# Keeping grids as f32 between two stages of a fused attention and convolution kernel

## What was changed

Grids are f32 in SBUF and in DRAM. Each chunk is written once, by ScalarE for an even chunk and by VectorE for an odd one. The transposes of the first stage take the f32 grid (nine groups of four units for ten groups that ended in a single unit). In DRAM the eight images of a grid position stand beside each other, so the second stage loads a head's grid of one kind with one transfer in place of eight. There the f16 high parts are made by ScalarE for k, v and q while it copies rows of blocks, and the low parts by VectorE for k and by GpSimd for v and q; one copy covers four images and one column shift, where before it covered two images with both parts.

```diff
-PART = 37 * 128
-NG = 10
+NG = 9
+GRIDS = POS * GRID
...
-        G = [sb(f"G{i}", [128, 2 * PART], f16) for i in range(3)]
+        G = [sb(f"G{i}", [128, GRIDS], f32) for i in range(3)]
...
                 def store_grid(b, T):
-                    sp.wait_ge(g_done.sem, g_done.at(b, T * NCH + NCH - 1))
+                    wait_grid(sp, b, T * NCH + NCH - 2)
+                    wait_grid(sp, b, T * NCH + NCH - 1)
                     place = (T % 2) * 2 + T // 2 if T < 4 else T
-                    for part in range(2):
-                        sp.dma_start(dview(K.grids, (b * 6 + place) * (128 * POS * 2 * GRID) + part * GRID,
-                                           (POS * 2 * GRID, 128), (2 * GRID, POS), (1, GRID)),
-                                     view(G[T % 3], part * PART, (GRID, POS), (1, GRID)))\
-                            .then_inc(g_stored[T % 3].sem, 16)
+                    sp.dma_start(dview(K.grids, place * (128 * POS * NB * GRID) + b * GRID,
+                                       (POS * NB * GRID, 128), (NB * GRID, POS), (1, GRID)),
+                                 view(G[T % 3], 0, (GRID, POS), (1, GRID))).then_inc(g_stored[T % 3].sem, 16)
...
-                def split_qkv(b, T, n):
+                def write_grid(b, T, n):
 
                     act.wait_ge(p_full.sem, p_full.at(b, T * NCH + n))
-                    if n == 0:
-                        act.wait_ge(g_stored[T % 3].sem, g_stored[T % 3].at(b, 2 * (T // 3) - 1))
-                        if T < 3:
-                            act.wait_ge(zeroed.sem, zeroed.at(0, 4))
                     if T >= 4:
                         act.wait_ge(qf_done.sem, qf_done.at(b, -1))
                         act.activation(RF[:, T - 4, cols(n)], ps(("p", T, n))[:], ACT.Relu).then_inc(q_relu.sem, 1)
-                    act.activation(view(G[T % 3], grid_offset(n), (GRID, 2), (GW, 16), (1, 16)),
-                                   view(ps(("p", T, n)), 0, (256, 2), (16, 16), (1, 16)), ACT.Copy)\
-                        .then_inc(g_high.sem, 1)
+                    if n == 0:
+                        act.wait_ge(g_stored[T % 3].sem, g_stored[T % 3].at(b, T // 3 - 1))
+                        if T < 3:
+                            act.wait_ge(zeroed.sem, zeroed.at(0, 4))
+                    if n % 2 == 0:
+                        act.activation(view(G[T % 3], grid_offset(n), (GRID, 2), (GW, 16), (1, 16)),
+                                       view(ps(("p", T, n)), 0, (256, 2), (16, 16), (1, 16)), ACT.Copy)\
+                            .then_inc(g_done[0].sem, 1)
...
-                def split_qkv(b, T, n):
-                    dve.wait_ge(g_high.sem, g_high.at(b, T * NCH + n))
-                    off, dims = grid_offset(n), ((GRID, 2), (GW, 16), (1, 16))
-                    nc.vector.tensor_tensor(view(G[T % 3], off + PART, *dims),
-                                            view(ps(("p", T, n)), 0, (256, 2), (16, 16), (1, 16)),
-                                            view(G[T % 3], off, *dims), ALU.subtract).then_inc(g_done.sem, 1)
+                def write_grid(b, T, n):
+                    if n % 2:
+                        dve.wait_ge(p_full.sem, p_full.at(b, T * NCH + n))
+                        if n == 1:
+                            dve.wait_ge(g_stored[T % 3].sem, g_stored[T % 3].at(b, T // 3 - 1))
+                            if T < 3:
+                                dve.wait_ge(zeroed.sem, zeroed.at(0, 4))
+                        if T >= 4:
+                            dve.wait_ge(q_relu.sem, q_relu.at(b, (T - 4) * NCH + n))
+                        nc.vector.tensor_copy(view(G[T % 3], grid_offset(n), (GRID, 2), (GW, 16), (1, 16)),
+                                              view(ps(("p", T, n)), 0, (256, 2), (16, 16), (1, 16)))\
+                            .then_inc(g_done[1].sem, 1)
...
-                    pe.wait_ge(g_done.sem, g_done.at(b, T * NCH + n - 3))
+                    wait_grid(pe, b, T * NCH + n - 3)
...
-                        for u in range(units(g)):
-                            for part in range(2):
-                                ins = nc.tensor.matmul(ps((kind, t, g))[:, u * 128:(u + 1) * 128],
-                                                       view(G[T % 3], part * PART + (4 * g + u) * 128, (1, 128)),
-                                                       K.id16[:], start=part == 0, stop=part == 1)
+                        for u in range(4):
+                            ins = nc.tensor.transpose(ps((kind, t, g))[:, u * 128:(u + 1) * 128],
+                                                      G[T % 3][:, (4 * g + u) * 128:(4 * g + u + 1) * 128], K.id32[:])
...
-        P = [{k: sb(f"P{k}{i}", [128, NB, 2 * GRID], f16) for k in KIND} for i in range(2)]
+        P = [{k: sb(f"P{k}{i}", [128, NB, GRID], f32) for k in KIND} for i in range(2)]
...
-        def rows_of_blocks(kind, odd, m, dx):
-
-            raw = view(P[odd][kind], 2 * m * 2 * GRID + dx, (GRID, 4), (GW, GW), (1, BLOCKS))
-            return view(X[odd][kind], (2 * m * 4 + dx) * SHIFTED, (2 * SHIFTED, 4), (BLOCKS, GW), (1, BLOCKS)), raw
+        def rows_of_blocks(kind, odd, i, part):
+
+            half, dx = i // 2, i % 2
+            return view(X[odd][kind], ((half * 4 * 2 + part) * 2 + dx) * SHIFTED,
+                        (4 * SHIFTED, 4), (BLOCKS, GW), (1, BLOCKS))
+
+        def grid_rows(kind, odd, i):
+            half, dx = i // 2, i % 2
+            return view(P[odd][kind], half * 4 * GRID + dx, (GRID, 4), (GW, GW), (1, BLOCKS))
...
                 def load_grids(odd, h, kind, again=True):
                     if again:
-                        sp.wait_ge(dense[kind].sem, dense[kind].at(h - 2, 2 * PAIRS - 1))
-                    for b in range(NB):
-                        sp.dma_start(P[odd][kind][:, b, :],
-                                     dview(K.grids, (KIND[kind] * HEADS + h) * (D * POS * 2 * GRID)
-                                           + b * (6 * 128 * POS * 2 * GRID),
-                                           (2 * GRID, POS), (POS * 2 * GRID, D), (1, 2 * GRID)))                            .then_inc(p_in[odd][kind].sem, 16)
+                        sp.wait_ge(split[kind].sem, split[kind].at(h - 2, 3))
+                    sp.dma_start(P[odd][kind][:], dview(K.grids, (KIND[kind] * HEADS + h) * (D * POS * NB * GRID),
+                                                        (NB * GRID, POS), (POS * NB * GRID, D), (1, NB * GRID)))\
+                        .then_inc(p_in[odd][kind].sem, 16)
...
-                def lay_dense(odd, use, former, h):
-                    pool.wait_ge(p_in[odd]["v"].sem, p_in[odd]["v"].at(use, NB - 1))
-                    pool.wait_ge(full["v"].sem, full["v"].at(former, PAIRS - 1))
-                    pool.wait_ge(gated.sem, gated.at(h, -1))
-                    pool.tensor_tensor(gate[:, 1:2], gate[:, 0:1], gate[:, 0:1], ALU.add).then_inc(gated.sem, 1)
-                    for m in range(PAIRS):
-                        for dx in range(2):
-                            dst, raw = rows_of_blocks("v", odd, m, dx)
-                            pool.tensor_copy(dst, raw).then_inc(dense["v"].sem, 1)
+
+                def rows_low(kind, odd, h):
+                    for i in range(4):
+                        pool.wait_ge(dense[kind].sem, dense[kind].at(h, i))
+                        pool.tensor_tensor(rows_of_blocks(kind, odd, i, 1), grid_rows(kind, odd, i),
+                                           rows_of_blocks(kind, odd, i, 0), ALU.subtract).then_inc(split[kind].sem, 1)
 
                 def body(pool, hp, odd, h, following):
                     if following:
-                        lay_dense(1 - odd, hp + odd, h - 1, h + 1)
-
-                lay_dense(0, 0, -1, 0)
+                        rows_low("v", 1 - odd, h + 1)
+                        rows_low("q", 1 - odd, h + 1)
+
+                rows_low("v", 0, 0)
+                rows_low("q", 0, 0)
                 heads(pool, body)
 
             @block.scalar
             def _(act):
-                def lay_dense(odd, use, former, m):
-                    if m == 0:
-                        act.wait_ge(p_in[odd]["k"].sem, p_in[odd]["k"].at(use, NB - 1))
-                        act.wait_ge(full["k"].sem, full["k"].at(former, PAIRS - 1))
-                    for dx in range(2):
-                        dst, raw = rows_of_blocks("k", odd, m, dx)
-                        act.activation(dst, raw, ACT.Copy).then_inc(dense["k"].sem, 1)
+                def rows_high(kind, odd, use, former):
+                    act.wait_ge(p_in[odd][kind].sem, p_in[odd][kind].at(use, 0))
+                    act.wait_ge(full[kind].sem, full[kind].at(former, PAIRS - 1))
+                    for i in range(4):
+                        act.activation(rows_of_blocks(kind, odd, i, 0), grid_rows(kind, odd, i), ACT.Copy)\
+                            .then_inc(dense[kind].sem, 1)
...
+                        if following and m < 3:
```

(79 more changed lines are left out.)

2 lines of the change are left out of this document (removed).

## What the kernel has to compute

```python
qkv = conv1x1(group_norm(x), w_qkv)                  # 768 channels
agg = conv1x1_grouped(depthwise_conv5x5(qkv, w_dw), w_pw)   # 96 groups
q, k, v = split(concat(qkv, agg))                    # 64 heads of 8 channels
kv = relu(k).T @ [v, 1]
out = relu(q) @ kv
x = x + conv1x1(out[..., :-1] / (out[..., -1:] + EPS), w_proj)
x = x + quantised_conv3x3(group_norm(x), weight) + bias
```

## Baseline

| | before |
|---|---|
| time, median of 3 runs | 3404.47 us (3398.29 to 3412.2) |
| profiled execution: its own time, its span | 3382.42 us, 3380.6 us |
| PE busy | 3098.5 us (92%) |
| DVE, ACT, POOL busy | 2043.3, 1377.6, 989.0 us |
| mean granted TensorE clock | 0.962 |
| stage 1, about 0 to 1290 us: DMA share in 400 to 1220 us | 0.80 |
| stage 2, in 1300 to 2400 us: PE busy, DMA share | 1031.65 of 1100 us, 0.58 |

### Profiler output for the unedited kernel

The page is one execution under the profiler, slowest core; times in us unless marked ns, Lnnn a source line. Parts: engine busy times, 40 slices in busy tenths (PEclk is TensorE's granted clock), DMA queues, the critical chain, the costliest instruction groups (busy, mean ns, idle before and its releaser), DMA issues. The chain is left out here.

```text
span 3380.6 us, 78561 instructions
## 1 busy us (share of the span) xinstructions
PE 3098.5 (92%) x29456; PEld 2115.3 (63%) x29456; DVE 2043.3 (60%) x3811; ACT 1377.6 (41%) x2193; POOL 989.0 (29%) x881
## 2 busy tenths in 40 slices
PE   3888989998999996899999999999986999999999
PEld 1555556555565664788787888887873555555554
DVE  7766667676676663444444444444437887777873
ACT  3637364655556553344444444444423222222220
POOL 5032222213130403323222222222225444443430
PEclk9999999999999998999999999999987999999999
DMA  6877878787888686565555565555523344333331
GB/s 186 173 195 138 209 136 214 151 179 166 173 177 172 156 142 191 148 160 154 143 154 154 143 159 148 144 155 153 145 81 108 105 138 138 131 132 115 129 114 69
DMA packets 505863, 505.14 MB, mean 149 GB/s; under 512 B 32049, under 2 KB 412081, under 8 KB 505521
## 3 DMA queue, kind: packets, MB, share of 16 engines
q1 hardware_dynamic: 505520, 500.14, 58.9%
HBM read 277.06 MB, written 222.95 MB: 148 GB/s over the span
## 5 line engine op out<-in xcount | busy, mean ns | idle before, releaser
L1696 PE MATMUL bank<-o_XQ,o_w 128*128 128x512 f16 x2304 | 517.4, 383 | 4.2 <-POOL o_XQ L1346 4.0
L116 PE MATMUL bank<-c_W5k,c_Xk 128*128 128x128 f16 x2048 | 366.1, 224 | 52.9 <-ACT c_Xk L1011 46.9
L1696 PEld LDWEIGHTS bank<-o_XQ,o_w 128*128 128x128 f16 x2304 | 225.1, 98 | 273.8 <-issue 9.8
L529 DVE TENSOR_TENSOR d_G<-bank,d_G 128x512 f16<-128x512 f32 x384 | 262.6, 686 | 172.7 <-ACT d_G L386 165.7
L117 PE MATMUL bank<-c_W5k,c_Xk 128*128 128x128 f16 x2048 | 366.1, 224 | 0.0
L118 PE MATMUL bank<-c_W5k,c_Xk 128*128 128x128 f16 x2048 | 366.1, 224 | 0.0
L116 PE MATMUL bank<-c_W5v,c_Xv 128*128 128x128 f16 x2048 | 354.0, 220 | 3.5 <-DMA c_W5v<-kern 3.5
L117 PE MATMUL bank<-c_W5v,c_Xv 128*128 128x128 f16 x2048 | 353.8, 220 | 0.0
L118 PE MATMUL bank<-c_W5v,c_Xv 128*128 128x128 f16 x2048 | 353.5, 220 | 0.0
L116 PE MATMUL bank<-d_XH,d_wqh 128*128 128x512 f16 x768 | 300.3, 391 | 38.9 <-DVE d_G L529 21.8
L386 ACT ACTIVATE d_G<-bank 128x512 f16<-128x512 f32 x384 | 232.7, 608 | 214.3 <-PE bank L118 214.3
(11 more groups left out here) (178 smaller groups left out, 7914.1 us busy)
## 6 DMA issues: line engine op xcount, KB each, us to landing
grids<-d_G SPq DMA_DIRECT2D x96, 1156.0 KB, 15.6
c_Pk<-grids SPq DMA_DIRECT2D x256, 144.5 KB, 2.8
c_Pv<-grids SPq DMA_DIRECT2D x256, 144.5 KB, 2.8
c_Pq<-grids SPq DMA_DIRECT2D x256, 144.5 KB, 2.9
d_X<-xp SPq DMA_DIRECT2D x32, 1024.0 KB, 14.3
d_XR<-xp SPq DMA_DIRECT2D x64, 512.0 KB, 4.0
x1a<-d_XR SPq DMA_DIRECT2D x64, 512.0 KB, 5.2
qconv<-c_Q SPq DMA_DIRECT2D x256, 128.0 KB, 2.4
```

The lines of the kernel that those rows point to most:

```text
L116: nc.tensor.matmul(out, wh, mh, start=start, stop=False)
L529: nc.vector.tensor_tensor(view(G[T % 3], off + PART, *dims), view(ps(("p", T, n)), 0, (256, 2), (16, 16), (1, 16)), view(G[T % 3], off, *d ...
L1696: ins = nc.tensor.matmul(ps(("c", i))[:], w1[:, tap * 2 + kt, mt * 128:(mt + 1) * 128], view(XQ[par], kt * PADW * PADW + (8 * n + tap // 3 ...
```

## Timing with the edit

Faster: a run takes 3.2% less time than it did.

| | before | after |
|---|---|---|
| time, median | 3408.31 us (3398.29 to 3412.2) | 3294.09 us (3288.72 to 3297.07) |
| ratio, 95% interval | | 0.9675, 0.9658 to 0.9693 |
| profiled execution: span | 3380.6 us | 3286.9 us |

The change is 114.2 us, 3.25%, faster; the forecast was 3352 us, 52 us faster. The kernel before took 3382 us in its profiled execution, less than in any timed one, so the two traces show 93.7 us of the 114.

A forecast was written before the change was run, and what follows sets the result against it. TensorE, the busiest engine, was taken to wait in the first stage for evacuations, the residual add and the denominators: 3404 - 45 - 7 + 8 = 3360, and 3352 us with hidden idle time; range 3305 to 3400.

The forecast's parts named there:

- The DMA queue, filled with grid stores of small pieces, is what delays it: First stage: stores in 578-byte pieces delay the residual tile's load, for which VectorE waits 80.5 us; 1156-byte pieces land loads sooner.
- Of the 62.9 us in those three rows I take back about 45: First stage: TensorE's waits for chunk evacuations (21.8 us), residual add (20.9) and denominators (20.2) shrink by about 45 us.
- 8 us for all that the rows hide: Idle time hidden by overlapping matmuls should go too, taking the forecast from 3360 to 3352 us.
- The denominators stand behind that add on VectorE: First stage: TensorE's 20.2 us wait for the denominators was put down to their queueing behind the residual add on VectorE.
- The pair ACT, then DVE, is no longer a chain, and each has half the work: First stage: one of each chunk's two evacuations goes and ScalarE and VectorE take turns; part of the 45 us.
- I take the transposes' cost as equal: First stage, TensorE: transposing one f32 operand costs the same as transposing two f16 parts.
- 7 us for nine groups: First stage: nine groups for ten save a short round at each of 16 pairs, perhaps a quarter of 29.7 us.
- The stage gains nothing, and its start costs about 8 us more: Second stage: TensorE nearly full, so no gain; its start costs 8 us as v and q wait for ScalarE and GpSimd.

## Looking back

### Why the prediction was right in its sign and wrong in its size

**The main cause.** In the first stage TensorE is held by two things in a row, and the change relieves both at once. One is the DMA queue, busy with grid stores: their packets took 685 us of 16 engines' time before and 405 us after for the same bytes. With stores of 576 and 580 bytes put back into the changed kernel, it went from 0.9675 to 0.9942 of the kernel before, 2.7 of the 3.25%. The other is a stall of VectorE of 5.5 to 6.8 us at the start of an image, 31.6 us in all, which the changed kernel doesn't have. In the kernel before each covers the other: larger stored pieces alone gave 0.9992, the stall removed alone (by 12 tiny instructions ahead of VectorE's loop) 1.0001, both together 0.9901. So the pair is shown to be worth 1.0% in the kernel before, and small pieces 2.7% in the changed one. Why the changed kernel, whose VectorE also fetches instructions at an image's start, has no stall there wasn't found.

**"The DMA queue, filled with grid stores of small pieces, is what delays it".** Right in that the size of the stored pieces sets how long the add waits: with small pieces put back into the changed kernel the add held TensorE 95.3 us for 18.5, and with large pieces in the kernel before 6.2 for 20.9. The run with small pieces overstates, since its 765 us of packets are more than the 685 of before; how much of the 3.25% the pieces alone would be worth in the changed kernel isn't measured. But the loads behind the stores did not land sooner with the change, as was forecast: 6.5 us from issue to landing on the mean, for 6.4 before, and VectorE's wait for them was 85.8 us for 80.5.

**"Of the 62.9 us in those three rows I take back about 45".** The failed step is how the sum was sized: the first stage's gain was read off three rows of TensorE's waits (those for the chunk evacuations, the residual add and the denominators), with 8 us for all that the rows hide, and the second stage was put down as a cost of 8 us. The three rows gave back 26.4 us (21.8 + 20.9 + 20.2 before, 17.6 + 18.5 + 0.4 after), less than forecast, and 19.8 of it are the denominators'. The first stage became 74.3 us shorter all the same, where the terms 45, 7 and 8 make 60. The rows hold only idle time that overlapping matmuls don't hide; gaps counted from start to start fell by 38.2 us, from 177.1 to 138.9. And the rows leave out the clock: the half-clock loss fell from 45.1 to 19.1 us. That loss is the largest thing that the sum had no term for. In the two traces the rest of the miss is the second stage, 21.5 us shorter for 8 longer, which is largely scatter (below); a further 20 us is that the profiled execution of the kernel before was faster than the timed ones.

**"The denominators stand behind that add on VectorE".** Wrong. They stood behind a stall of VectorE at the head of its loop over images, without a named wait. The same trace showed it: among VectorE's waits before, the denominators had "issue" for 31.6 us, five times, 6.8 at the longest. The Trainium skill, in "Runtime: NRT & Kernel Launch", section "Instruction fetch mechanics", says that a taken branch whose target isn't in the window that was fetched ahead forces a fetch by DMA before the engine goes on. The trace agrees as far as it shows: the stall stands right behind the jump back, a packet on the instruction queue starts 2.3 to 3.2 us ahead of its end, and 12 instructions more ahead of the loop removed both the stall and those packets (22 from 400 to 1100 us before, none and one with them), in two kernels. Where in a program it comes was not predicted: 20 instructions in the changed kernel did not bring it, but took that kernel's 22 packets down to two.

**"The pair ACT, then DVE, is no longer a chain, and each has half the work".** True and small. With a second evacuation put back the kernel took 0.9712, and with one evacuation left wholly to VectorE 0.9673, on one chip: the chain, or ScalarE's part in it, is worth 0.2 to 0.4%, VectorE's halved load nothing measurable.

**"I take the transposes' cost as equal", and 7 us for nine groups.** The first held: at the full clock an f32 transpose took 110 ns, two f16 matmuls of 56 ns each 112. The second was low: the two stretches of transposes and sums went from 19.6 and 18.9 us an image to 18.8 and 18.1, by 1.6 us, 13 us in eight images, of which 8.6 us are less work of TensorE.

**"The stage gains nothing, and its start costs about 8 us more".** No cost was seen. Its second stage took 1190.5 us before and 1169.0 after, but in three other runs whose second stage is the old one it took 1177.0 to 1182.1, and in five others with the new one 1170.1 to 1179.5. The means over all of them are 1182 and 1174 us, so some 8 of the 21.5 us may be the change's, which is no more than the runs scatter, and they come from chips of different speed. GpSimd's subtractions took 2187 ns and stayed hidden. The wait for the first rows of k grew, 18.4 us for 15.8; one of 8.8 us at the first sum over keys was gone.

**What stays open.** On one chip the kernel before with large stored pieces and without the stall took 0.9901, and the changed one, with 20 tiny instructions ahead of VectorE's loop, 0.9729, 1.7% less. The second evacuation is up to 0.4% of it and nine groups about 0.4% (13 of 3371 us). The remaining 0.9% or more was not isolated; the store packets took 59 ns in the one and 54 in the other, and the first stage's half-clock loss was 26.3 and 11.4 us, which may be cause or consequence.

### What to carry to other kernels

When one wait is taken off a path and the time stays, look whether another of the same size has appeared later in the same round: here two causes, each worth nothing measurable alone, were worth 1.0% together. Among an engine's idle times take "issue" rows seriously at the head of a loop, since nothing in the source shows them. Store in long pieces: packets, not bytes, filled the queue. Pieces that lay one behind the other in DRAM took still less of it (302 us of 16 engines' time for 405) and gave the shortest first stage, 1191.2 us, but the whole kernel's ratio, 0.9687, was no better than the change's 0.9675.

### What the runs showed of the hardware

The price of a packet was not its bytes. Stored pieces of 578 bytes took 40 ns and of 1156 bytes 54 ns, 14 and 21 bytes a ns. The Trainium skill, in "DMA: Bandwidth & Descriptors", section "Specifications", gives 512 bytes as the least transfer for line rate; both sizes here are above it, and the measurement shows that twice the length still moved 1.5 times the bytes in a ns (1.7 times by the sums, 685 and 405 us for the same bytes). Of two pieces of nearly the same length in one run, those of 580 bytes took 35 ns and those of 576, which start 580 bytes into a row, 52 ns.

In the profiled execution of the kernel before with 12 memsets, a VectorE cast from f32 to f16 took 20.70 us:

```profile
10.89 20.70 DVE L629 TENSOR_SCALAR d_wqh<-d_RF 128x1536 f16<-128x1536 f32 x1 [6.60 <-DMA d_wp<-wpT]
```

It took 3.97 us in the other run of the kernel before with 12 memsets on VectorE, and 3.58 in the kernel before. In all of them GpSimd's memsets of the grids run beside it; in this one:

```profile
6.03 23.85 POOL L318 MEMSET d_G<- 128x9472 f16 x3 [5.56 <-issue]
```

The cast ends at 31.59 us, 0.8 us behind the end of the memset that follows these three (29.81 to 30.77 us), and the memset behind that one took 1.78 us for the 0.96 of its like. In the kernel before the cast ends at 14.83 us, again 0.8 us behind a memset's end (14.02), and the next memset took 8.81 us for 7.99. In every run's trace the cast ends 0.8 us behind the end of one of GpSimd's memsets; what differs is how many it let pass. The Trainium skill, in "SBUF — State Buffer", section "Who interferes with whom", tells of a port pair that VectorE and GpSimd share under an exclusive lock; the traces agree in that the cast always got through only between two memsets. Letting three more pass put TensorE's start at 43.7 us for 27.0. In the changed kernel the memsets are 3952 ns each for about 7990, so there is less of it to meet.

The same gap of 2.4 to 3.3 us of TensorE at each second head of the second stage, a loop's round, came with a stretch at half the clock in most rounds of the kernel before and in two after. The loss at half the clock in the second stage was 24.6 and 8.9 us in these two, 11.6 to 13.4 in the other runs with the old second stage and 16.1 to 19.4 in five others with the new one; it is left as scatter.
